# One gather of 52 in each block but the first: SyncE reads its 128 rows, VectorE copies them into place

**Trace summary.** The page is one execution under the profiler, slowest core; times in us unless marked ns, Lnnn a source line. Parts: engine busy times, 40 slices in busy tenths (PEclk is TensorE's granted clock), DMA queues, the critical chain, the costliest instruction groups (busy, mean ns, idle before and its releaser), DMA issues.

```text
span 631.9 us, 8473 instructions
## 1 busy us (share of the span) xinstructions
PE 573.8 (91%) x2534; PEld 460.8 (73%) x2534; DVE 148.6 (24%) x465; ACT 213.4 (34%) x682; POOL 394.3 (62%) x423
## 2 busy tenths in 40 slices
PE   6899998789878997899789987998899999999998
PEld 1588887568767886687668866876678877888886
DVE  1111120013001211130004010311122204754365
ACT  1223232223222322232223222322223414998575
POOL 5777777777777777777777777777777771000000
PEclk9789989998998889999989798979997999999999
DMA  8963333334332333234323432364233321000000
GB/s 265 324 150 29 26 28 27 27 27 27 27 27 27 26 26 28 26 27 28 27 27 27 28 26 27 27 160 26 27 26 28 28 26 10 1 2 0 1 0 2
DMA packets 18139, 26.79 MB, mean 42 GB/s; under 512 B 7699, under 2 KB 7947, under 8 KB 18124
## 3 DMA queue, kind: packets, MB, share of 16 engines
q0 software_dynamic: 13312, 13.87, 28.0%
q1 hardware_dynamic: 4496, 12.66, 5.7%
q10 hardware_dynamic: 316, 0.07, 0.1%
HBM read 26.56 MB, written 0.02 MB: 42 GB/s over the span
## 4 chain that ended last, share of the span: by engine, by line
PE 44%; DMA 26%; issue 13%; POOL 11%; ACT 3%; DVE 2%; SPq 0%; ACTq 0%; POOLq 0%; DVEq 0%
DMA emb<-in_table,idx_now 24%; PE bank L744 23%; PE bank L819 14%; POOL emb L255 11%; PE bank L787 2%; DMA h<-in_w 2%; PE bank L735 2%; ACT junk L293 2%; DVE idx_now L477 1%; PE bank L718 1%; PE bank L777 1%; DVE bank L494 0%; SPq L218 0%; ACT h L421 0%; ACT x_sb L286 0%
## 5 line engine op out<-in xcount | busy, mean ns | idle before, releaser
L255 POOL DMA_INDIRECT emb<-in_table,idx_now x416 | 393.5, 946 | 129.7 <-issue 115.4
L744 PE MATMUL bank<-x_sb,w_sb 128*128 128x256 f32 x1664 | 396.7, 395 | 2.4 <-ACT x_sb L286 2.4
L744 PEld LDWEIGHTS bank<-x_sb,w_sb 128*128 128x128 f32 x1664 | 324.5, 200 | 47.9 <-ACT x_sb L286 3.6
L293 ACT ACTIVATE junk<-emb 128x128 bf16<-128x128 f32 x208 | 64.1, 308 | 230.3 <-DMA emb<-in_table,idx_now 217.9
L494 DVE TENSOR_TENSOR bank<-emb,bank 128x260 f32<-128x260 f32 x91 | 39.3, 432 | 314.3 <-DMA emb<-in_table,idx_now 314.3
L735 PE MATMUL bank<-ident,emb 128*128 128x128 f32 x208 | 45.7, 305 | 44.5 <-DMA emb<-in_table,idx_now 44.4
L735 PEld LDWEIGHTS bank<-ident,emb 128*128 128x128 f32 x208 | 25.1, 147 | 71.7 <-DMA emb<-in_table,idx_now 63.0
L286 ACT ACTIVATE x_sb<-bank 128x256 f32<-128x256 f32 x104 | 38.5, 371 | 87.1 <-PE bank L735 86.9
L819 PE MATMUL bank<-hhi,w2hi 128*128 128x512 f32 x128 | 50.8, 397 | 0.0
L819 PE MATMUL bank<-hhi,w2lo 128*128 128x512 f32 x128 | 50.4, 394 | 0.0
L819 PE MATMUL bank<-hlo,w2hi 128*128 128x512 f32 x128 | 39.0, 396 | 0.3 <-DVE hlo L613 0.3
(11 more groups left out here) (83 smaller groups left out, 172.0 us busy)
## 6 DMA issues: line engine op xcount, KB each, us to landing
emb<-in_table,idx_now POOLq DMA_INDIRECT x416, 3.3
w_sb<-in_w SPq DMA_DIRECT2D x13, 512.0 KB, 19.7
h<-in_w SPq DMA_DIRECT2D x6, 512.0 KB, 8.1
w2raw<-in_w SPq DMA_DIRECT2D x8, 256.0 KB, 5.5
h<-in_w SPq DMA_DIRECT2D x1, 256.0 KB, 13.5
idx_all<-in_cat SPq DMA_DIRECT2D x1, 182.0 KB, 2.4
cont_sb<-in_cont_t SPq DMA_DIRECT2D x8, 13.0 KB
diag<-in_cont_diag ACTq DMA_DIRECT2D x1, 45.5 KB, 2.1
```

Source lines behind the costliest of these rows:

```text
L255: nc.gpsimd.indirect_dma_start(out=emb[:, j, at:at + ROW], out_offset=None, in_=table, in_offset=bass.IndirectOffsetOnAxis(ap=idx_now[:, j ...
L293: nc.scalar.activation(junk[:, :], emb[:, j, k * PAIR + 1:k * PAIR + 1 + P], ACT.Square, accum_out=esq[:, ds(b * BT + j, 1), k]).then_inc( ...
L744: return nc.tensor.matmul(acc[c], w1_sb[:, k, c * P:(c + 1) * P], x_sb[:, k, :], start=False, stop=stop, skip_group_check=True)
```

**Timings so far.**

| what | value |
|---|---|
| time, median of 3 (range) | 632.64 us (632.58 to 633.37) |
| the profiled execution: its time, its span | 633.66 us, 631.9 us |
| granted clock of TensorE, mean of the span | 0.951 |
| busy: TensorE, GpSimd, ScalarE, VectorE | 573.8, 394.3, 213.4, 148.6 us |
| TensorE waits for gathered rows at L735, 100 to 500 us | 43.7 us in 40 waits, longest 2.0 us |
| gathers: count, median from issue to landing | 416, 3.3 us |
| W2 reads on SyncE: first issue, issue of all eight, landing | 414.2 us, 3.8 us, 5.5 us each |

**Task.**

```python
B, F_CAT, F_CONT, V, D = (2048, 26, 13, 12500, 64)
H1, H2 = (1024, 512)
first_cat = cat_t1[fidx, cat_feats]
fm_first = jnp.sum(first_cat, axis=1) + jnp.sum(first_cont, axis=1)
emb_cat = cat_t2[fidx, cat_feats]
E = jnp.concatenate([emb_cat, emb_cont], axis=1)
s = jnp.sum(E, axis=1)
fm_second = 0.5 * jnp.sum(s * s - jnp.sum(E * E, axis=1), axis=1)
deep = E.reshape(E.shape[0], -1)
h = jax.nn.relu(_batchnorm(deep @ W1 + b1, g1, be1))
h = jax.nn.relu(_batchnorm(h @ W2 + b2, g2, be2))
deep_out = (h @ W3 + b3)[:, 0]
out_pos = jax.nn.sigmoid(bias + fm_first + fm_second + deep_out)[:, None]
return jnp.concatenate([1.0 - out_pos, out_pos], axis=1)
```

**Modification.** From the second block on, the gather of the last feature for the block's second tile (pair 12, tile 1, second half) is left out on GpSimd. SyncE reads its 128 rows one by one into one of two buffers, `row_sb`; the row numbers are prepared once by VectorE and loaded into SyncE's registers 16 at a time. SyncE's small load of continuous features goes into the middle of each fetch. Before it adds pair 11, VectorE copies the buffer into `emb`. Those who read pair 12 wait for one gather less and for the copy. VectorE's loop now takes two blocks an iteration. The index list `cat_rows` is laid out on the host, in tile order.

```diff
@@ -220,9 +230,31 @@
             sp.dma_start(cont_sb[0:CONT, :], cont_t[:, 0:BC]).then_inc(cont_in, 16)
             for k in range(KT):
                 sp.dma_start(w1_sb[:, k, :], w1[k * P:(k + 1) * P, :]).then_inc(w1_in[k], 16)
-            with sp.Fori(1, BLOCKS) as b:
+            def cont_load(b):
                 sp.wait_ge(cont_used, b + EMPTY)
                 sp.dma_start(cont_sb[0:CONT, :], cont_t[:, ds(b * BC, BC)]).then_inc(cont_in, 16)
+
+            def fetch_rows(i, t):
+
+
+                for r0 in range(0, P, ROWS_READ):
+                    if r0 == P // 2:
+                        cont_load(2 * i + t)
+                    _, rows = nc.values_load_multi_w_load_instructions(
+                        rows_idx[0:1, ds(i, 1), t * P + r0:t * P + r0 + ROWS_READ].rearrange("p a n -> p (a n)"),
+                        engines=(mybir.EngineType.SP,), min_val=0, max_val=CAT * VOCAB - 1,
+                        skip_runtime_bounds_check_because="the vector engine clamps them")
+                    for j, row in enumerate(rows):
+                        p = r0 + j
+                        sp.dma_start(row_sb[p:p + 1, t, :], table[ds(row, 1), :]).then_inc(rows_landed[t], 16)
+
+            sp.wait_ge(rows_step, ROWS_STEPS)
+            fetch_rows(0, 1)
+            with sp.Fori(1, BLOCKS // 2) as i:
+                sp.wait_ge(rows_copied, 2 * i)
+                fetch_rows(i, 0)
+                sp.wait_ge(rows_copied, 2 * i + 1)
+                fetch_rows(i, 1)
             for k in range(C1):
                 sp.dma_start(w2raw[:, k, :], w2[k * P:(k + 1) * P, :]).then_inc(w2_in, 16)
...
                         for half in range(2):
                             at = k * PAIR + half * ROW
                             f = 2 * k + half
+                            held = (k, j, half) == (ROWS_K, ROWS_J, ROWS_HALF)
+                            if held and rows_elsewhere:
+                                continue
                             nc.gpsimd.indirect_dma_start(
                                 out=emb[:, j, at:at + ROW], out_offset=None, in_=table,
                                 in_offset=bass.IndirectOffsetOnAxis(ap=idx_now[:, j, f:f + 1], axis=0),
-                            ).then_inc(gathered[k], 16)
+                            ).then_inc(rows_gathered if held else gathered[k], 16)
 
             gather(0, AHEAD_FIRST)
             with pool.Fori(1, BLOCKS) as b:
-                gather(b, AHEAD)
+                gather(b, AHEAD, True)
 
         @block.scalar
         def _(act):
             act.dma_start(diag[:, :], cont_diag).then_inc(diag_in, 16)
             act.dma_start(ctab[:, :], cont_tab).then_inc(ctab_in, 16)
             act.dma_start(par[:, :], params).then_inc(par_in, 16)
+            act.dma_start(rows_idx, cat_rows).then_inc(rows_in, 16)
             act.dma_start(m_sb[CONT:CROWS, :], b1_row).then_inc(b1_in, 16)
             for free in acc_free:
                 act.sem_inc(free, EMPTY)
@@ -287,7 +323,9 @@
 
             def square(b, k):
 
-                act.wait_ge(gathered[k], 16 * 2 * BT * (b + 1))
+                act.wait_ge(gathered[k], 16 * (2 * BT - (k == ROWS_K)) * (b + 1))
+                if k == ROWS_K:
+                    act.wait_ge(rows_copied, b + 2)
                 for j in range(BT):
                     act.wait_ge(squared, (b + 1) * (BT * KT) + (BT * k + j))
                     nc.scalar.activation(junk[:, :], emb[:, j, k * PAIR + 1:k * PAIR + 1 + P], ACT.Square,
@@ -444,6 +482,7 @@
             for free in (misc_read, fm_step):
                 dve.sem_inc(free, EMPTY)
             dve.sem_inc(summed, KT)
+            dve.sem_inc(rows_copied, EMPTY)
             nc.vector.memset(eps[:, :], EPS).then_inc(eps_ready, 1)
             nc.vector.memset(idx_all[:, TILES * CAT:], 0)
...
-            def add_up(b, k):
+
+            dve.wait_ge(rows_in, 16)
+            x, w = rows_idx, x_sb[0:1, KT - BLOCKS // 2:, :]
+            nc.vector.tensor_scalar(w, x, 0, VOCAB, ALU.is_lt, ALU.mult).then_inc(rows_step, 1)
+            dve.wait_ge(rows_step, 1)
+            nc.vector.tensor_tensor(w, w, x, ALU.add).then_inc(rows_step, 1)
+            dve.wait_ge(rows_step, 2)
+            nc.vector.tensor_scalar(w, w, 0, VOCAB - 1, ALU.max, ALU.min).then_inc(rows_step, 1)
+            dve.wait_ge(rows_step, 3)
+            nc.vector.tensor_scalar(x, w, (2 * ROWS_K + ROWS_HALF) * VOCAB, None, ALU.add).then_inc(rows_step, 1)
+            def add_up(b, k, first=False):
 
                 rows = emb[:, :, k * PAIR:(k + 1) * PAIR]
-                dve.wait_ge(gathered[k], 16 * 2 * BT * (b + 1))
+                dve.wait_ge(gathered[k], 16 * (2 * BT - (k == ROWS_K)) * (b + 1))
+                if k == ROWS_K and first:
+                    dve.wait_ge(rows_gathered, 16)
+                    dve.sem_inc(rows_copied, 1)
+                if k == ROWS_K:
+                    dve.wait_ge(rows_copied, b + 2)
                 if k == 0:
                     nc.vector.tensor_copy(tot, rows).then_inc(summed, 1)
                 else:
@@ -537,9 +591,17 @@
 
             for k in range(LEAD):
                 start_block(0, k)
-            with dve.Fori(0, BLOCKS - 1) as b:
+            def copy_rows(i, t):
+
+                dve.wait_ge(rows_landed[t], 16 * P * (i + t))
+                at = ROWS_K * PAIR + ROWS_HALF * ROW
+                nc.vector.tensor_copy(emb[:, ROWS_J, at:at + ROW], row_sb[:, t, :]).then_inc(rows_copied, 1)
+
+            def whole_block(b, i, t, first=False):
                 for k in range(LEAD, KT):
-                    add_up(b, k)
+                    if k == COPY_AT and not first:
+                        copy_rows(i, t)
+                    add_up(b, k, first)
                     stage_indices(k, (b + 1) * BT)
                 dve.wait_ge(summed, (b + 2) * KT)
                 fm_terms(b, tot)
@@ -548,9 +610,17 @@
                     if m in NEXT_AT:
                         start_block(b + 1, NEXT_AT[m])
 
+            whole_block(0, 0, 0, True)
+            whole_block(1, 0, 1)
+            with dve.Fori(1, BLOCKS // 2 - 1) as i:
+                whole_block(2 * i, i, 0)
+                whole_block(2 * i + 1, i, 1)
+            whole_block(BLOCKS - 2, BLOCKS // 2 - 1, 0)
 
             b = BLOCKS - 1
             for k in range(LEAD, KT):
+                if k == COPY_AT:
+                    copy_rows(BLOCKS // 2 - 1, 1)
                 if k < ADDED_EARLY:
                     add_up(b, k)
...
@@ -729,7 +799,9 @@
                 s = k % TP
                 if k == TP:
                     pe.wait_ge(misc_read, b + (1 + EMPTY))
-                pe.wait_ge(gathered[k], 16 * 2 * BT * (b + 1))
+                pe.wait_ge(gathered[k], 16 * (2 * BT - (k == ROWS_K)) * (b + 1))
+                if k == ROWS_K:
+                    pe.wait_ge(rows_copied, b + 2)
                 pe.wait_ge(x_ready, tp_free(b, k))
                 for j in range(BT):
```

More of the change, by code:

```diff
@@ L47 @@
 FM_STEPS = 7
+ROWS_READ = 16
+ROWS_STEPS = 4
+COPY_AT = KT - 2
+ROWS_K, ROWS_J, ROWS_HALF = KT - 1, BT - 1, 1
 ADDED_EARLY = 8
@@ L50, with build @@
 CROWS = CONT + 1
-def build(nc, table, cat, cont_t, cont_tab, cont_diag, w1, w2, b1_row, params, out):
+def build(nc, table, cat, cat_rows, cont_t, cont_tab, cont_diag, w1, w2, b1_row, params, out):
     f32, f32r = mybir.dt.float32, mybir.dt.float32r
@@ L108, in build @@
     bn1 = place("bn1", [P, 5, C1], f32)
+    row_sb = place("row_sb", [P, 2, ROW], f32)
     kt_bytes = H1 * 4
@@ L126, in build @@
     out_shift = place("out_shift", [P, 1], f32)
+    rows_idx = h1[0:1, C1 - BLOCKS // 2:, BATCH - BC:].bitcast(i32)
     raw = h1[:, :, :].rearrange("p c (s n) -> p (c s) n", n=H1)
@@ L157, in build @@
         slot_open = sem("slot_open")
+        rows_in, rows_step, rows_copied, rows_gathered = (
+            sem("rows_in"), sem("rows_step"), sem("rows_copied"), sem("rows_gathered"))
+        rows_landed = [sem(f"rows_landed{t}") for t in range(2)]
         m_done, m_ready = sem("m_done"), sem("m_ready")
@@ L241, in _, with gather @@
                                     base=0, pattern=[[-1, P]], channel_multiplier=1).then_inc(ident_made, 1)
-            def gather(b, ahead):
+            def gather(b, ahead, rows_elsewhere=False):
                 for k in range(KT):
@@ L890 @@
     cat = np.ascontiguousarray(x["r_cat_feats"].reshape(TILES, P, CAT).transpose(1, 0, 2).reshape(P, TILES * CAT))
+    tiles = x["r_cat_feats"].reshape(TILES, P, CAT)
+    cat_rows = np.ascontiguousarray(tiles[ROWS_J::BT, :, 2 * ROWS_K + ROWS_HALF].reshape(1, BLOCKS // 2, 2 * P))
     cont_t = np.ascontiguousarray(x["r_cont_feats"].T)
@@ L898 @@
     arrays = {
-        "table": table.reshape(CAT * VOCAB, ROW), "cat": cat, "cont_t": cont_t, "cont_tab": cont_tab,
+        "table": table.reshape(CAT * VOCAB, ROW), "cat": cat, "cat_rows": cat_rows, "cont_t": cont_t, "cont_tab": cont_tab,
         "cont_diag": cont_diag.reshape(P, CONT_KT * CONT), "w1": x["W1"], "w2": x["W2"],
```

**After the run.** The edit cost 0.57% of the run time.

The changed kernel takes 636.65 us (median of 9 runs, 634.26 to 637.91) against 633.14 us before in the same comparison: 1.0057 times, 95% interval 1.0045 to 1.007. It is slower by 0.6%; the forecast was 625.2 us. Its profiled execution took 636.62 us with a span of 634.5 us (before: 633.66 and 631.9) and a mean granted clock of 0.946 (0.951), so the spans differ by 2.6 us. The sum of TensorE's busy time is 570.2 us (573.8): no work was added there, so the difference must be waiting.

What follows compares the result with a forecast made beforehand. GpSimd's gathers were taken to set the pace until the last block, which TensorE bounds. Six gathers fewer ahead of it gave 632.6 - 7.5 = 625.1 us, with copy and fetches fitting in; predicted 625.2 us, range 623.2 to 655.

Steps and rivals of the forecast that it cites:

- gathers pace the blocks: While rows are gathered, GpSimd's gathers, starting every 1.25 us, set the pace; only the last block is bound by TensorE.
- six removed gathers: Six of the seven gathers taken out lie ahead of the last block's start, worth 7.5 us; the seventh gives nothing.
- VectorE's copy is free: VectorE's added copy, about 0.3 us in a block, fits in its idle time of some 5 us for each pair.
- 128 reads and eight register loads take 63 us: SyncE's fetch: 128 reads take 59 us, plus eight loads at half a microsecond each, within a block of 63.7 us.
- the likeliest case: On SyncE, each register load of 16 indices costs half a microsecond, so a fetch takes 63 us and just fits.
- W2 is the only load at stake: On SyncE only W2 was dated: fetches end at 463 us, W2 some 10 us later; ScalarE wants it about 471 us.
- the path to slower: Loads cost 1.3 us, fetches 69 us; W2 at 515 us stops ScalarE; kernel near 668 us; slower by over 0.2%: 0.38.

**Why the prediction was wrong.**

The main cause of the slowdown, outright: reading one gather's 128 rows keeps SyncE busy for 64.6 us, and 65.4 us in the mean of the seven fetches, while a block of the remaining 51 gathers lasts 63.7 us. SyncE's queue also holds two loads that others wait for, and both come late behind the reads. The tile of continuous features stands in the middle of each fetch, and ScalarE waited 8 to 19 us for it in every block, 102.1 us in all. Most of that was made up again; what reached the end came from the last three waits. TensorE began the third pair of the last block at 481.1 us, against 471.1 with the reads left out and 478.2 in the kernel before, and from there to the end all three took 153.4 to 153.7 us. Some 2 us of it are matmuls that ran at a lower granted clock behind the last wait. W2 stands behind the last fetch, and ScalarE waited 9.4 us for it: here this cost nothing more, but with the tile loaded early enough it would have held the kernel at 637.37 us. Everything that the removed gather saved was lost, and 3.5 us more.

- **That gathers pace the blocks, and that six removed gathers are worth 6 x 1.25 = 7.5 us: right.** With the reads left out and the tile and W2 loaded as before, the kernel took 625.75 us against 632.80, a gain of 7.05 us. With the reads kept and both loads moved out of their way it took 626.4 to 626.5 us, so the forecast of 625.2 us would have nearly come true.
- **That VectorE's copy is free: right.** It is in that run of 625.75 us, and took 0.19 us, where 0.3 us was forecast.
- **That 128 reads and eight register loads take 63 us and just fit in a block: this step failed, by a small margin with a large effect.** A register load of 16 indices took 1.14 us, and with the gaps around it adds about 1.5 us, where the likeliest case had 0.5. A read takes 0.41 us from start to start, against the 0.46 that was worked out. The two errors partly cancel: 64.6 us against 63, and 3.4 us more at the loop's turn, 65.4 us in the mean. Fetches that were to end at 463 us ended at 481.0. The tile's lateness grew with them: waits of 8 to 16.7 us were made up within a block, and those of 17.5 us and more only in part. With only half of the rows read, and both loads left where they were, the kernel took 625.95 us.
- **That W2 is the only load at stake: this was the missing step.** The prediction dated W2, the second layer's weights, and not the small tile of continuous features, although the diff puts the tile in the middle of the fetch. ScalarE needs the tile after the seventh pair of the block before (432.8 us for the last one in the kernel before, 427.2 with the reads left out) and got it at 450.0 us. With the tile loaded a quarter of a fetch (16 us) later the kernel took 15.6 us more, 652.24 us. With the tile a quarter of a fetch earlier it took 637.37 us, no less, because W2 was then 17.3 us late. W2 moved ahead of the last fetch, alone, gave 635.66 us. Both moved, all on SyncE, gave 626.50 us.
- **That a late W2 stops ScalarE and the path to slower runs through it: the mechanism is real, its size was not.** That path had fetches of 69 us, W2 at 515 us and a time near 668 us. The fetches ended at 481.0 us. With the tile a quarter of a fetch earlier, the late W2 by itself cost 637.37 - 626.50 = 10.9 us; in the changed kernel the loss came through the tile.

The tile and W2 hid each other: each alone was enough to hold the kernel at 635.7 to 637.4 us, so a trace that shows 102 us of waits for one and 9.4 us for the other must not be read as a share of blame.

The Trainium skill, "Runtime: NRT & Kernel Launch", section on instruction fetch mechanics, puts register loads from the device memory at about 200 ns a register; taken over to these loads that would be an estimate of 3.2 us for 16 and some 78 us for a fetch. Here 16 registers loaded from on-chip memory took 1.14 us, 71 ns each, and the measurement decides. The Trainium skill, "Trainium Kernel Development and Optimization", section on key constraints, says that issuing DMAs from several engines saves only the sequencer's issue time, as all run on the same DMA engines. The trace agrees: the mean busy share of the DMA engines was 0.35 to 0.37 from 70 to 370 us (before: 0.34 to 0.38), gathers landed after 3.3 us in both kernels, and what was short was SyncE's own time.

**What to carry to other kernels.**

Before work is given to an idle engine, add up what its instructions cost there in one period of the kernel and compare it with the period: at 65.4 against 63.7 us the helper falls further behind in each. Then list everything else that stands in the same in-order queue, date each item, and find its first reader, not its last. A small load can be late for several blocks at no cost and then, once the delay is longer than a block can make up, carry it to the end: here waits of up to 16.7 us were made up, and later ones of 17.5 and 19.4 us only in part. When two late items come from one queue, move both before judging either.

**What the runs showed of the hardware.**

- A read of one 260-byte row with a computed address keeps SyncE for 0.41 us from start to start, though its three instructions last 0.22, 0.04 and 0.03 us. The transfer instruction of a 13-row tile took 0.31 us, so of these two the one with fewer rows is the cheaper.
- A register load of 16 values took 1.14 us on SyncE, the equivalent of nearly three reads.
- At the turn of SyncE's loop (two fetches an iteration) a period was 68.0 us instead of 64.6, without a wait on a semaphore. The chain of waits has 2.94 and 3.00 us of "issue" there. With the tile's load taken out of the loop the gaps were still there, 2.77 and 2.38 us. The queues for instructions moved 45 packets in the changed kernel, 15 in the kernel before and 17 with the reads left out. The Trainium skill, "Runtime: NRT & Kernel Launch", section on instruction fetch mechanics, says that a taken branch to instructions outside the fetched window stalls; whether that is the 3.4 us here is not shown.
- With 896 single-row reads beside them the gathers' median landing time was 3.3 us, as in the kernel before.
- After 10 us in which TensorE was busy for 5.70 us, its granted clock was 0.72 from 450 to 460 us. Sixteen matmuls took 5.71 us there and 3.62 us right after.
